# Layer 2 in half-length products over groups of two weight tiles and two token chunks

## The edit

Layer 2 is computed, for 12 groups in phase 1 and 10 in phase 2, by a 2x2 scheme of Strassen's kind: a group is two weight tiles and two chunks, each split in two halves along the 4096 inputs, and it needs seven products of 16 matmuls in place of eight, and four low-rank matmuls as before. VectorE makes sums of token halves once for each phase, of weight halves once for each group, in place; the low-rank block's difference too. Some results leave PSUM in two steps: a part with bias and residual, and later the rest, from another bank. The first four tiles of each phase, and those after the groups, stay as they were.

The token sums lie where chunks 2 and 3 (phase 1) or 0 and 1 (phase 2) lay. So chunks 2 and 3 are read from DRAM into a staging tile, normalised there, stored to DRAM and read again at the end of phase 1, and their low-rank step moves to the start of phase 2. The transposing transfers go: each unit of phase 2 is turned by four products with the identity on TensorE, copied by ScalarE, stored, and read again after the last group; what comes after the last group is copied straight into place. GpSimd adds the groups' results and squares to the running sums.

```diff
-    u += [(1, n, tc) for tc in (0, 1) for n in range(GRP)]
-    u += [(1, n, tc) for n in range(GRP, KT) for tc in (0, 1)]
-    u += [(2, n, tc) for n in range(KT - DIR) for tc in (2, 3)]
+GROUPS_OF = {1: 12, 2: 10}
+HALF = KT // 2
+def make_steps():
...
+    for ph, c in ((1, 0), (2, 2)):
+        u += [(ph, n, c, 0) for n in range(GRP)]
+        u += [(ph, n, c + 1, 0) for n in range(GRP)]
+        end = GRP + 2 * GROUPS_OF[ph]
+        for n in range(GRP, end, 2):
+            u += [(ph, n, c, 1), (ph, n, c, 2)]
+            if n > GRP:
+                u += [(ph, n - 2, c, 3), (ph, n - 2, c, 4)]
+            u += [(ph, n, c, 6), (ph, n, c, 5), (ph, n, c, 7)]
+        u += [(ph, end, c, 0), (ph, end - 2, c, 3), (ph, end - 2, c, 4),
+              (ph, end, c + 1, 0)]
+        u += [(ph, n, c + j, 0)
+              for n in range(end + 1, KT if ph == 1 else KT - DIR)
+              for j in (0, 1)]
     return u
...
+        elif k == 0 and n < GRP:
+            banks.append((1, 2, 0)[(n + GRP * (tc % 2)) % 3])
+        elif k == 0:
+            m = 2 * (n - GRP - 2 * GROUPS_OF[ph]) + tc % 2
+            banks.append((0, 2, 0, 3, 1, 2, 0, 3)[m])
+        elif k in (1, 4, 6, 7):
+            banks.append((n - GRP) // 2 % 2)
+        else:
+            banks.append(2 if k == 2 else 3)
...
+def make_events():
+    ev = []
+    for i, (ph, n, tc, k) in enumerate(STEPS):
+        b = BANK[i]
+        ev += {0: [(i, WHOLE, ph, n, tc, b, 0)],
+               1: [(i, PART, ph, n, tc, b, 0)],
+               2: [(i, REST, ph, n, tc, b, 0)],
+               3: [(i, REST, ph, n, tc + 1, b, 1)],
+               4: [(i, WHOLE, ph, n + 1, tc, b, 0)],
+               5: [],
+               6: [(i, PART, ph, n, tc + 1, b, 1)],
+               7: [(i, PART, ph, n + 1, tc + 1, b, 0),
+                   (i, REST, ph, n + 1, tc + 1, 3, 0)]}[k]
+    return ev
...
+POOL_SUMS += [_i + 1 for _i, (_ph, _n, _tc, _e) in enumerate(OUTS)
+              if _i >= 136 and (STEPS[EVENTS[_e - 1][0]][3]
+                                or (_ph == 2 and 0 < _n < GRP))]
...
+                sy.dma_start(
+                    nstg[q % NSTG].rearrange("p (k t) -> p k t", t=TW),
+                    piece(rdr[tc], q)).then_inc(s_nl[q % NSTG], 16)
...
+            for q in range(32):
+                sy.wait_ge(s_x1, 32 + q + 1)
+                sy.dma_start(
+                    piece(x1dr[q // 16], q),
+                    nstg[q % NSTG].rearrange("p (k t) -> p k t", t=TW)
+                ).then_inc(s_nst[q % NSTG], 16)
...
+            for tc in (2, 3):
+                for p in range(8):
+                    k = (1, 2, 3, 4)[2 * (tc - 2) + p // 4]
+                    sy.wait_ge(s_unit, STEP_NO[(1, group_end(1), 0,
+                                                {1: 5, 2: 6, 3: 7, 4: 4}[k])])
+                    sy.dma_start(
+                        xpiece(tc, p).rearrange("p (k t) -> p k t", t=TW),
+                        x1dr[tc - 2, 4 * p:4 * p + 4, :, :].transpose([1, 0, 2])
+                    ).then_inc(s_r[tc % 2][p], 16)
...
+            for n in range(0, end, BACK):
+                for tc in (2, 3):
+                    tiles = BACK + (tc == 2 and n + BACK == end)
+                    sy.dma_start(ytok(tc, n, tiles),
+                                 tdr[tc - 2, :, n * TW:(n + tiles) * TW]
+                                 ).then_inc(s_vt, 16)
...
+            def turn(o):
+                j = o - TURN0
+                t.wait_ge(s_evict, OUTS[o][3])
+                if 5 <= j < 7:
+                    t.wait_ge(s_g, 4)
+                elif j:
+                    t.wait_ge(s_tc, j if j < 5 else j - 1)
+                for b in range(4):
+                    mm = t.matmul(turn_bank(j)[:, b * 128:(b + 1) * 128],
+                                  stg[o % NST][:, b * 128:(b + 1) * 128],
+                                  ident[:, :], start=True, stop=True)
+                mm.then_inc(s_turn, 1)
...
+            def product(i):
+                ph, n, tc, k = STEPS[i]
+                a = tile_no(ph, n)
+                bank = banks[BANK[i]]
+                if k == 1:
+                    t.wait_ge(s_w[SLOT[a]], 16 * LOADS[a])
+                if k == 4:
+                    t.wait_ge(s_w[SLOT[a + 1]], 16 * LOADS[a + 1])
+                made = {5: 1, 7: 2, 6: 3, 3: 5}.get(k)
+                if made:
+                    t.wait_ge(s_ws, 5 * group_no(ph, n) + made)
+                summed = {5: 4, 6: 8, 7: 12, 4: 16}.get(k)
+                if (ph, n, k) == (2, GRP, 5):
+                    t.wait_ge(s_tc, 5)
+                if summed and n == GRP:
+                    t.wait_ge(s_t, 16 * (ph - 1) + summed)
+                t.wait_ge(s_evict, FREE[i])
+                for kt in range(HALF):
+                    w = {1: wblk(a, kt), 2: wblk(a, HALF + kt),
+                         3: wblk(a, HALF + kt), 4: wblk(a + 1, HALF + kt),
+                         5: wsum[:, kt * 128:(kt + 1) * 128],
+                         6: wblk(a, kt), 7: wblk(a + 1, kt)}[k]
+                    x = {1: xt(tc, kt), 2: xt(tc, HALF + kt),
+                         3: xt(tc + 1, HALF + kt), 4: xsum(ph, 4, kt),
+                         5: xsum(ph, 1, kt), 6: xsum(ph, 2, kt),
+                         7: xsum(ph, 3, kt)}[k]
+                    mm = t.matmul(bank[:, :], w, x,
+                                  start=(kt == 0 and k in (1, 2, 5)),
+                                  stop=(kt == HALF - 1 and k in (1, 6, 7)),
+                                  skip_group_check=True)
+                    if i in STATS_STEP and kt == STATS_STEP[i][1]:
+                        stats(STATS_STEP[i][0], STATS_STEP[i][0] % 4)
+                    if kt == 8:
+                        for o in TURN_IN.get(i, ()):
+                            turn(o)
+                if k in (2, 3, 4, 5):
+                    w = {2: wblk(a, KT), 3: dl[group_no(ph, n) % 2][:, :],
+                         4: wblk(a + 1, KT), 5: wblk(a + 1, KT)}[k]
+                    o = (tc + (k in (3, 5))) * TW
+                    mm = t.matmul(bank[:, :], w, g_t[:, o:o + TW],
+                                  start=False, stop=True,
+                                  skip_group_check=True)
+                mm.then_inc(s_unit, 1)
...
+                if kind == PART:
+                    v.wait_ge(s_evict, e)
+                    if ph == 2 and n <= GRP + 1:
+                        for r in range(4):
+                            v.wait_ge(s_tst[r], 16 * (2 - r // 3))
+                    v.scalar_tensor_tensor(part[ph][p], bank, bias, res,
+                                           ALU.add, ALU.add).then_inc(s_evict, 1)
+                    v.wait_ge(s_evict, e + 1)
+                    return
...
+                if kind == REST:
+                    v.tensor_tensor(dst, bank, part[ph][p], ALU.add
+                                    ).then_inc(s_evict, 1)
...
+            def sum_x(ph, j):
+                k, h = (1, 2, 3, 4)[j // 4], j % 4
+                c = 0 if ph == 1 else 2
+                at_ = lambda tc, kt: xpiece(tc, kt // 4)
...
+                lo, hi = 4 * h, HALF + 4 * h
+                a, b = {1: (at_(c + 1, lo), at_(c, lo)),
+                        2: (at_(c + 1, hi), xsum(ph, 1, lo, 4)),
+                        3: (at_(c + 1, hi), at_(c + 1, lo)),
+                        4: (at_(c, hi), xsum(ph, 2, lo, 4))}[k]
+                if k in (2, 4):
+                    v.wait_ge(s_t, 16 * (ph - 1) + j - 3)
+                v.tensor_tensor(xsum(ph, k, lo, 4), a, b, ALU.subtract
+                                ).then_inc(s_t, 1)
+            def quarter(i, h):
+                return wt[SLOT[i]][:, h * HALF * 128:(h + 1) * HALF * 128]
+            def sum_w(ph, n, m):
+                a = tile_no(ph, n)
+                g = 5 * group_no(ph, n)
+                if m == 1:
+                    v.wait_ge(s_w[SLOT[a + 1]], 16 * LOADS[a + 1])
+                    v.tensor_tensor(wsum, quarter(a + 1, 0), quarter(a + 1, 1),
+                                    ALU.add).then_inc(s_ws, 1)
+                    return
+                v.wait_ge(s_ws, g + m - 1)
+                if m == 2:
+                    v.wait_ge(s_w[SLOT[a]], 16 * LOADS[a])
+                    v.tensor_tensor(quarter(a + 1, 0), quarter(a, 0),
+                                    quarter(a + 1, 0), ALU.subtract
+                                    ).then_inc(s_ws, 1)
+                elif m == 3:
+                    v.tensor_tensor(quarter(a, 0), wsum, quarter(a, 0),
+                                    ALU.subtract).then_inc(s_ws, 1)
+                elif m == 4:
+                    v.tensor_tensor(quarter(a, 1), quarter(a, 1), quarter(a, 0),
+                                    ALU.subtract).then_inc(s_ws, 1)
+                else:
+                    v.tensor_tensor(dl[group_no(ph, n) % 2][:, :],
+                                    wblk(a, KT), wblk(a + 1, KT),
```

(218 more changed lines are left out.)

344 lines of the change are left out of this document (182 added, 162 removed).

## What the kernel has to compute

```python
def _L0_attn_ref(data, mask, weight, bias):      # layer 1
    ...
    w = wb.reshape(N, K)          # 32x32 blocks whose mask sums to 0 are cleared
    out = jnp.einsum('bsk,nk->bsn', data, w) + bias
    return out
def _L0_ffn_ref(x, Wb, bias, Wr, A, Bm):         # layer 2
    xf = x.reshape(-1, x.shape[-1])
    logits = xf @ Wr.T
    probs = jax.nn.softmax(logits, axis=-1)
    topk_p, topk_i = jax.lax.top_k(probs, TOP_K)
    ...
    h = jnp.einsum('ti,eri->ter', xf, A)
    lora = jnp.einsum('ter,te,eor->to', h, w, Bm) * SCALING
    base = xf @ Wb.T + bias
    out = (base + lora).reshape(*x.shape[:-1], D_OUT)
    return out
x = _layernorm(x + _L0_attn_ref(x, ...), axis=-1)
x = _layernorm(x + _L0_ffn_ref(x, ...), axis=-1)
```

## Where the time went without the edit

| | |
|---|---|
| time, median of 3 runs | 1955.85 us (1952.54 to 1986.18) |
| profiled execution, its own span | 1947.4 us |
| PE busy | 1866.7 us, 96% of the span |
| DVE busy | 994.4 us, 51% |
| ACT busy | 209.9 us, 11% |
| POOL busy | 155.1 us, 8% |
| mean granted TensorE clock, median of the dies | 0.988 and 0.990 |

### One profiled run, no edit

How to read it: one execution, slowest core, us unless ns; L and a number is a source line. 1 busy time by engine, 2 the same in 40 slices (tenths; PEclk the granted TensorE clock), 3 DMA queues, 4 the chain that set the end, 5 groups by cost and what they waited for, 6 DMA issues and landing times.

```text
span 1947.4 us, 25439 instructions; the slowest of 8 cores (1937.8 to 1947.4 us)
## 1 busy us (share of the span) xinstructions
PE 1866.7 (96%) x8712; PEld 848.9 (44%) x8712; DVE 994.4 (51%) x1393; ACT 209.9 (11%) x353; POOL 155.1 (8%) x251
## 2 busy tenths in 40 slices
PE   1698999999999999999999999999999999999997
PEld 0243444444444444444444444444444444444443
DVE  3323655545555455566864877233234666642224
ACT  0000100000000000001101010010001001000025
POOL 2400000000000000003312000000000000000000
PEclk9899999999999999999999999999999999999989
DMA  9999988888888888898957544443547999986937
GB/s 145 175 190 178 138 130 109 107 117 125 112 108 113 125 118 104 121 180 181 177 148 131 98 94 88 82 92 75 97 97 123 198 211 184 198 160 103 115 95 286
DMA packets 163775, 264.32 MB, mean 136 GB/s; under 512 B 54784, under 2 KB 120576, under 8 KB 151872
## 3 DMA queue, kind: packets, MB, share of 16 engines
q0 software_dynamic: 30320, 154.48, 49.0%
q1 hardware_dynamic: 69840, 75.68, 21.7%
q10 hardware_dynamic: 63488, 32.55, 7.3%
HBM read 333.98 MB, written 58.72 MB: 202 GB/s over the span
## 4 chain that ended last, share of the span: by engine, by line
PE 84%; DMA 7%; another core or an unknown queue 2%; ACTq 2%; DVE 2%; SPq 1%; issue 1%; POOL 0%; ACT 0%; DVEq 0%; POOLq 0%
PE pm L625 77%; PE pm L657 3%; DMA X<-xk 2%; DMA ovA<-mask 2%; ACTq L1020 2%; DMA X<-ovB 1%; PE ph L527 1%; PE pm L561 1%; DMA ovB<-X 1%; SPq L459 1%; DVE bs L684 1%; PE plog L533 0%; POOL X L373 0%; PE pstA L511 0%
## 5 line engine op out<-in xcount | busy, mean ns | idle before, releaser
L625 PE MATMUL pm<-X,wt 128*128 128x512 bf16 x7232 | 1582.3, 379 | 3.5 <-DVE wt L706 3.5
L625 PEld LDWEIGHTS pm<-X,wt 128*128 128x128 bf16 x7232 | 707.1, 98 | 858.0 <-issue 9.1
L736 DVE SCALAR_TENSOR_TENSOR stg<-pm,bat,ovB 128x512 bf16<-128x512 f32 x120 | 90.1, 751 | 325.3 <-PE pm L625 254.3
L1009 ACT ACTIVATE sq<-stg 128x512 f32<-128x512 bf16 x192 | 121.0, 630 | 1249.1 <-DVE stg L736 871.6
L758 DVE TENSOR_TENSOR S<-S,sq 128x512 f32<-128x512 f32 x222 | 153.7, 692 | 43.9 <-ACT sq L1009 24.7
L684 DVE TENSOR_REDUCE bs<-ovA 128x2 f32<-128x2048 bf16 x64 | 143.5, 2279 | 29.0 <-DMA ovA<-mask 29.0
L740 DVE SCALAR_TENSOR_TENSOR stg<-pm,bft,X 128x512 bf16<-128x512 f32 x64 | 47.9, 750 | 173.5 <-PE pm L561 165.9
L751 DVE TENSOR_TENSOR S<-S,stg 128x512 f32<-128x512 f32 x168 | 116.4, 693 | 29.1 <-DVE stg L736 19.4
L596 PE MATMUL pm<-X,wt 128*128 128x512 bf16 x256 | 62.2, 407 | 55.8 <-DMA X<-xk 37.4
L740 DVE SCALAR_TENSOR_TENSOR ovB<-pm,bft,X 128x512 bf16<-128x512 f32 x56 | 42.0, 750 | 139.5 <-PE pm L561 113.0
L363 POOL DMA_DIRECT2D wt<-wb x63 | 33.8, 536 | 792.0 <-PE pm L561 762.5
(11 more groups left out here) (112 smaller groups left out, 519.9 us busy)
## 6 DMA issues: line engine op xcount, KB each, us to landing
wt<-wb POOLq DMA_DIRECT2D x63, 1056.0 KB, 10.5
ovA<-mask POOLq DMA_DIRECT2D x64, 512.0 KB, 8.4
wt<-w POOLq DMA_DIRECT2D x27, 1024.0 KB, 15.3
X<-xk POOLq DMA_DIRECT2D x32, 512.0 KB, 53.4
ovB<-X SPq DMA_DIRECT2D x512, 32.0 KB, 7.1
rdr<-stg ACTq DMA_DIRECT2D x128, 128.0 KB, 8.4
X<-rdr SPq DMA_DIRECT2D x32, 512.0 KB, 10.6
out<-ovA SPq DMA_DIRECT2D x64, 256.0 KB, 8.8
```

What stands on the lines that cost most here:

```text
L625: mm = t.matmul(bank[:, :], wblk(tile_no(ph, n), kt), xt(tc, kt), start=(kt == 0), stop=(ph == 0 and kt == KT - 1))
L736: v.scalar_tensor_tensor(dst, bank, bat[:, n:n + 1], xres[i % NXR], ALU.add, ALU.add).then_inc(s_evict, 1)
L1009: sc.activation(sq[i % NSQ][:, :], src, AF.Square).then_inc(s_sq, 1)
```

## On the chip

The kernel now needs 2.6% more time.

The changed kernel took 2003.12 us (median, 1997.69 to 2009.26) beside 1954.19 us of the kernel before: ratio 1.0257, 95% interval 1.0188 to 1.0326. It is slower, clear of the noise; whether by more than 2% the interval leaves open. The ratio and its interval leave out an execution in the chip's slower state, so the ratio is not quite the quotient of the two medians.

A forecast was written before the change was run, and what follows sets the result against it. The prediction took TensorE to set the time where the change acts. From 1956 us it took 76 for products and 3 for transposes, added 16 for turning and 14 for waits: 1907 us, 1884 to 1934 eight times in ten.

The forecast's parts named there:

- Products saved: Layer 2's 22 groups: each loses 16 of 132 matmuls, 352 x 0.216 = 76 us saved; a group falls from 28.5 to 25.0 us.
- Turning on TensorE: 56 turned tiles of four identity products add 12 to 22 us on TensorE; 16 us taken.
- VectorE nearly full: In each group, VectorE's weight sums, evictions and normalise steps take 20 to 25 us of 25: room, but little.
- The weight sum of 2048 elements: Four per group on VectorE, at most 2.4 us each, perhaps half.
- GpSimd's sums: Eight sums per group on GpSimd, 1.26 us each at most, take 10 us.
- 14 us for all waits: Waits in layer 2's groups and at the two seams were counted at 14 us together.
- The 3 us that the prediction counted back for the transposes by DMA: Removing the transposes by DMA, whose chain ends in a 28.99 us transfer holding ScalarE's queue, saves 3 us.
- The way to slower that the prediction named: Slow VectorE sums, GpSimd and late weights make groups 29.5 us; turning and seams add 30: about 2005 us; slower had chance 0.07.

## Review

### Why the prediction was wrong

The prediction was 1907 us, faster; measured were 2003.12 us against 1954.19 us, slower by 2.6%.

**The main cause.** In most of the groups TensorE had to wait, through VectorE, for small transfers that go out just behind the group's two weight loads. VectorE's filling steps (normalising chunks 2 and 3 in layer 2a, that is phase 1; finishing chunks 0 and 1 in layer 2b, phase 2) need DMA transfers of 256 KB: staging loads and stores that the change adds in 2a, output stores in 2b. These are on their way when the two weight tiles (1056 KB each) are, and share the DMA engines with them. A staging load that takes 2.6 to 3.1 us when no weights move takes 17 to 18 us when it goes out just behind the first weight load. The last filling step of a group, which runs over into the next, then finds its transfer not there; VectorE, in order, stands before it for 8 us, evictions stand behind, and TensorE finds its bank taken. With the weight loads cut to a thirty-third, and VectorE's and GpSimd's work as it was, the kernel took 1898.24 us, and such a group 25.03 in place of 31.30 us. With the staging transfers cut to an eighth in layer 2a alone it took 1963.56 us; of the eight groups there that had taken 30 to 32 us four fell to 25.04 us and four to 26 to 28, while 2b, left alone, kept its seven groups of 31 to 34 us.

**Products saved: right.** The prediction took 352 matmuls off, 76 us, and 25.0 us for a group. A group in which TensorE never waits, called undisturbed here, takes 25.03 us.

**Turning on TensorE: right, a little high.** It took 12 to 22 us, by bounds from the matmul's and the weight load's rows. A turned tile costs 0.22 us: undisturbed groups with four of them take 25.93 us in place of 25.04. 56 at that rate are 12.5 us; 16 were counted.

**VectorE nearly full: right in the sum, wrong in what it meant.** It took 20 to 25 us of work in a group of 25. Measured were 20.8 us, and with the weight loads out of the way they fit. The weight sum of 2048 elements takes 1.23 us when GpSimd is idle, half of the bound of 2.4. GpSimd's sums, counted at 1.26 us each at most, took 1.46 and 1.52 us on the mean; the two engines hold each other up (last section), but with the weight loads cut to a thirty-third the group took 25.03 us all the same.

**14 us for all waits: the step that failed.** The prediction had named the transfers, two weight tiles in the second half of a group at 10.5 us each, but gave them no price beyond that, and it did not count the 2 MB of staging or output that move beside them in a group with filling steps. The eight slow groups of 2a, between 1089.76 and 1363.22 us without the undisturbed one among them, took 248.4 us against 8 x 25.04: 48 us. The seven of 2b, between 1597.17 and 1851.08 us without the undisturbed one, took 228 us against 7 x 25.93: 46 us. TensorE's own waits for weight tiles are a small part of it, 6.2 us. At the start of the groups of 2b TensorE stood 11.75 us, because VectorE waited 10.45 us for the store of a turned tile whose place it was to write; at that of 2a 6.84 us, behind VectorE's token sums (timeline, start us, us):

```profile
1054.28 3.71 PE L842 MATMUL pm<-X,wt 128*128 128x512 bf16 x9 [6.84 <-DVE wt L1064]
...
1557.82 0.75 DVE L984 SCALAR_TENSOR_TENSOR ln<-pm,bft,X 128x512 f32<-128x512 f32 x1 [10.45 <-DMA tdr<-ln]
...
1561.73 5.78 PE L842 MATMUL pm<-X,wt 128*128 128x512 bf16 x16 [11.75 <-DVE wt L1064]
```

That is 113 us where 14 were counted, and 1954 - 76 + 12.5 + 113 = 2003.5 us, beside the measured 2003.12. That it meets so closely is partly luck, since the waits are read from one core of one execution. The 3 us that the prediction counted back for the transposes by DMA are not in this sum; no run shows them.

Before the change a weight load had the time of the three tiles in the other slots to arrive (some 43 us, an estimate from two units of 7.12 us for each tile), and little beside it in 2a: 9.8 us to landing in the stretch 1100 to 1400 us, and TensorE never idle. The busy share of the DMA engines, 0.48 from 1100 to 1500 us, could not show that. The change put the need for both tiles into one group of 25 us, frees their slots only after its third and fourth product, and put staging beside them.

The way to slower that the prediction named, a group of 29.5 us and 2005 us, came out in its time, but not in its cause: it blamed VectorE's sums and GpSimd first, and late weights last, and it had all 22 groups slow. In fact 15 were, and VectorE was idle for 10 us in one of them (31.30 us, 20.76 busy). That the time was near is luck.

**How much was order, how much bytes.** With two of a group's four filling steps moved ahead, to just after its first product, and the weight loads issued ahead of GpSimd's sums, no byte and no sum less, the kernel took 1952.13 us, ratio to the kernel before 1.0013 (0.9979 to 1.0047). So 51 of the 105 us that the cut weight loads gave back were the order of issue, and that only with both moves: with the filling steps moved alone it took 1986.55 us; in the group looked at GpSimd, in order, then issued a weight load 6.7 us after its slot was free. In the groups alone, by the traces, what they took beyond 25.04 and 25.93 us each fell from 95 to 43 us with the order changed, and to 5 with the weight loads cut. Against that, TensorE stood 18.45 in place of 11.75 us at the start of 2b's groups, where the first group's filling steps now came ahead of its weight sums. The rest was there with this order and gone with the weight loads cut; whether a still better order would hide it too, with all the bytes, was not tried. So order and bytes are both at work, and how much is bytes alone stays open.

The Trainium skill's page "DMA: Bandwidth & Descriptors", section "Queues, rings and completion order", states that each DMA engine takes turns between the queues that have work, a packet at a time. The traces agree in part: 32 KB that went out 0.5 us behind a weight load landed after 7.3 us, ahead of the weights' 11.3, and 256 KB at the same place in the changed kernel after 17.2 us. So a small transfer isn't held until the large one is through, but taking turns did not make it quick either: with no weights on their way 32 KB took 1.7 us.

### What to carry to other kernels

Where a change shortens a stage, price the transfers of that stage in the time that its buffers leave them: from the moment that a slot comes free to the moment that it is needed, with all that moves beside them, and not by the landing time of one transfer or the mean share of the DMA engines. An engine that works in order and stops for one small transfer stops all that stands behind it in its program: where it does two kinds of work, put what may wait for DMA where nothing urgent follows, and issue the next large load ahead of work that may stall.

### What the runs showed of the hardware that was not expected

VectorE's and GpSimd's adds hold each other up when they run together, and in these rows it is the one that starts second that is held. A weight sum that began 0.07 us before a GpSimd add took 1.23 us, as it does with GpSimd idle; the add took 2.27 us, where others took 1.27, and ended 1.11 us after the sum. The next weight sum began inside the add, took 2.10 us, and ended 1.09 us after it (timeline of the changed kernel):

```profile
1104.89 1.23 DVE L1060 TENSOR_TENSOR wt<-wt 128x2048 bf16<-128x2048 bf16 x1 [0.24 <-DVE ovB L984]
1104.96 2.27 POOL L537 TENSOR_TENSOR S<-S,sq 128x512 f32<-128x512 f32 x1
...
1106.22 2.10 DVE L1064 TENSOR_TENSOR wt<-ovA,wt 128x2048 bf16<-128x2048 bf16 x1
```

The Trainium skill's page "GPSIMD Engine Reference", section "Key points", says that the two share interfaces to SBUF and contend when VectorE reads two inputs from SBUF; these rows agree. In the groups of 25.03 us TensorE was never idle, so there it cost no time.
